# Projection, routing and the first mixture of experts in one program, with the blocks of the mixture listed in two parts

**Profiler page.** The page is one execution under the profiler, slowest core; times in us unless marked ns, Lnnn a source line. Parts: engine busy times, 40 slices in busy tenths (PEclk is TensorE's granted clock), DMA queues, the critical chain, the costliest instruction groups (busy, mean ns, idle before and its releaser), DMA issues. The chain is left out here.

```text
span 2173.2 us, 38786 instructions
## 1 busy us (share of the span) xinstructions
PE 1956.1 (90%) x15941; PEld 1714.1 (79%) x15941; DVE 1277.4 (59%) x1812; ACT 1147.0 (53%) x1249; POOL 433.0 (20%) x319
## 2 busy tenths in 40 slices
PE   4869999999978469999959889859999999999998
PEld 4869999999965269999947767548888888888886
DVE  6799988897756457777767133533424334243342
ACT  4699898887947445555533033234525345253451
POOL 2033222112122312222202301370101101011011
PEclk9979999999989779999979989969999999999999
DMA  6456655553212378888777321153424344243432
GB/s 252 157 205 201 196 186 180 166 174 31 73 51 83 131 232 251 250 248 251 196 241 238 100 78 73 71 156 110 138 97 140 99 123 136 96 140 105 126 107 98
DMA packets 166553, 325.28 MB, mean 150 GB/s; under 512 B 16107, under 2 KB 53099, under 8 KB 162272
## 3 DMA queue, kind: packets, MB, share of 16 engines
q1 hardware_dynamic: 148096, 287.56, 40.2%
q0 software_dynamic: 18336, 35.98, 7.9%
HBM read 227.23 MB, written 104.97 MB: 153 GB/s over the span
## 5 line engine op out<-in xcount | busy, mean ns | idle before, releaser
L795 PE MATMUL attn_acc<-heads_vals,gat_adj 128*128 128x99 bf16 x2048 | 284.8, 209 | 0.0
L2162 DVE TENSOR_TENSOR moe_w_lo<-moe_raw,moe_w_hi 128x2048 fp32r<-128x2048 f32 x64 | 146.8, 2294 | 234.0 <-ACT moe_w_hi L2119 234.0
L793 PE MATMUL attn_acc<-heads_vals,one_x 128*128 128x99 bf16 (+1 forms) x2048 | 239.9, 230 | 12.9 <-DVE one_x L707 9.1
L793 PE MATMUL attn_acc<-heads_vals,heads_mask 128*128 128x99 bf16 (+1 forms) x2048 | 239.2, 230 | 0.0
L2119 ACT CAST moe_w_hi<-moe_raw 128x2048 fp32r<-128x2048 f32 x64 | 122.1, 1908 | 207.1 <-PE moe_y_ps L2087 192.6
L660 ACT ACTIVATE heads_mask<-gat_s_row,heads_big_s 128x2048 fp8e4<-128x2048 f32 x104 | 197.8, 1990 | 31.7 <-PE attn_acc L795 31.7
L793 PEld LDWEIGHTS attn_acc<-heads_vals,one_x 128*128 128x128 fp8e4 x2048 | 197.7, 98 | 14.1 <-issue 13.7
L795 PE MATMUL attn_acc<-heads_vals,attn_below 128*128 128x99 bf16 x2048 | 204.3, 211 | 3.6 <-issue 3.5
L660 ACT ACTIVATE one_x<-gat_s_row,heads_big_s 128x2048 fp8e4<-128x2048 f32 x101 | 192.1, 1990 | 23.4 <-PE attn_acc L795 23.4
L173 PE MATMUL moe_h_ps<-moe_x_hi,moe_w_hi 128*128 128x512 f32 x512 | 200.5, 392 | 1.6 <-DVE moe_x_lo L2167 1.6
L174 PE MATMUL moe_h_ps<-moe_x_lo,moe_w_hi 128*128 128x512 f32 x512 | 200.4, 391 | 0.0
(11 more groups left out here) (360 smaller groups left out, 4760.4 us busy)
## 6 DMA issues: line engine op xcount, KB each, us to landing
moe_raw<-in_L_ffn_W_dram SPq DMA_DIRECT2D x64, 1024.0 KB, 5.2
sent<-all_zeros SPq DMA_DIRECT2D x10, 3084.0 KB
moe_wg<-in_L_ffn_w_gate_dram SPq DMA_DIRECT2D x23, 768.0 KB, 7.7
moe_wu<-in_L_ffn_w_up_dram SPq DMA_DIRECT2D x23, 768.0 KB, 10.0
moe_wd<-in_L_ffn_w_down_dram SPq DMA_DIRECT2D x23, 768.0 KB, 11.3
gat_s_row<-s_rows SPq DMA_DIRECT2D x16, 1024.0 KB, 6.4
sym_a<-in_adj_dram SPq DMA_DIRECT2D x32, 512.0 KB, 5.1
one_seq<-sent SPq DMA_DIRECT2D x23, 514.0 KB, 3.8
```

The costliest lines, as they stand in the source:

```text
L793: mm = pe.matmul(o[:, 0:first], mask[u][:, j, cols], both[:, 0:first], start=(j == 0 and b % 2 == 0), stop=(j == NT - 1), skip_group_check ...
L795: mm = pe.matmul(o[:, 3 * C1:6 * C1], second, both[:, 3 * C1:6 * C1], start=False, stop=(j == NT - 1), skip_group_check=True)
L2162: dve.tensor_tensor(w_lo[n % 2][:], raw[:, n % R], w_hi[n % 2][:], ALU.subtract).then_inc(w_low, 1)
```

**Starting point.**

- time, median of 3 runs: 2171.19 us (2168.92 to 2175.18)
- the profiled execution, its span: 2173.2 us
- PE busy: 1956.1 us (90%)
- VectorE (DVE) busy: 1277.4 us (59%)
- ScalarE (ACT) busy: 1147.0 us (53%)
- GpSimd (POOL) busy: 433.0 us (20%)
- TensorE clock granted, mean: 0.955 of full speed
- 700 to 750 us: PE busy, clock: 27.93 us of 50, 0.79
- 750 to 800 us: PE busy, clock: 21.12 us of 50, 0.66
- 800 to 850 us: PE busy, clock: 50.00 us of 50, 1.00

**Reference program.**

```python
x = x + gat(layernorm(x), adj, W_seq, a1, a2, W_out, b_out)   # 16 heads; ends in elu(hidden @ W_out + b_out)
# second sublayer, on xn = layernorm(x): 8 experts, each token goes to 2
probs = softmax(xn @ gate_w)
weights, chosen = top_k(probs, 2); weights = weights / weights.sum(-1)
cw = (one_hot(chosen, 8) * weights[..., None]).sum(1)
y = einsum('tei,eih->teh', silu(xn @ w_gate[e]) * (xn @ w_up[e]), w_down)   # 512 -> 384 -> 512
x = x + einsum('te,teh->th', cw, y)
x = x + gnn(layernorm(x), adj)                                # third sublayer
x = x + moe_capacity(layernorm(x), ...)                       # fourth: 8 experts, 512 -> 2048 -> 512
```

**Modification.**

- Projection, routing and mixture become one function and one program; the barrier and the clearing of semaphores between them go. Buffers of the projection are shared with the mixture's (the first raw weights lie where W_out and the scores lay, the second ones where x lay, once x is stored).
- Routing goes in four groups of four tiles. The last group's turning, scoring, choosing, ranking and placing happen inside the first two blocks of the mixture.
- The blocks are listed twice: after tile 12 (groups 0 to 2) VectorE lists five full blocks, after tile 16 the other 18. The first five need the sends of the first three groups alone. The last group's eight sends come after block 0's result is given back.
- A row carries both weights and the first expert's number; the second copy of each row goes. For each block VectorE picks the weight by comparing the expert's number, three small operations in place of one.
- The inverse root of the variance is worked out on VectorE from an integer guess and three Newton steps; ScalarE's Sqrt goes.
- The first six blocks stand unrolled, the rest in the loop.

```diff
-ROW = D + 2
+ROW = D + 4
...
-PASSED = [slice(0, 4), slice(4, 8), slice(8, 12), slice(12, 14), slice(14, 16)]
+PASSED = FOURS
 PASSED_OF = [g for g, tiles in enumerate(PASSED) for _ in range(tiles.start, tiles.stop)]
 PLACES = 3
-PASSED_TURN = [16, 28, 40, 46, 52]
-PASSED_SCORE = [21, 33, 45, 49, 54]
-PASSED_BACK = [22, 34, 46, 50, 55]
-PASSED_RANK = [25, 37, 49, 53, 56]
-CHOOSE_IN = [7, 11, 15, 17, 18]
-PLACE_IN = [8, 12, 16, 17, 18]
-STEPS = NT + 3
-
-
-def project_route(nc, k, hid, wide, w, w_in, b_out, x_sb, x_in, isolated, colhalf, colsum, spare, W_r, put_at, table, spill,
-                  block_expert, block_row):
+TURN_ROW_AT = [16, 16, 17, 17, 28, 28, 29, 29, 40, 40, 41, 41, 48, 48, 49, 49]
+PASSED_SCORE = [19, 31, 43, 50]
+PASSED_BACK = [20, 32, 44, 51]
+PASSED_RANK = [22, 34, 46, 52]
+CHOOSE_IN = [6, 10, 14]
+PLACE_IN = [7, 11, 15]
+SENT_AFTER = {0: (3,)}
+LAST_AT = PASSED_RANK[-1]
...
+LISTED = [Listed(2, slice(0, 5)), Listed(3, slice(5, NB0))]
+assert all(2 * P * PASSED[s.group].stop - E * (BR - 1) > BR * (s.blocks.stop - 1) for s in LISTED[:-1])
+LISTED_OF = [i for i, s in enumerate(LISTED) for _ in range(s.blocks.start, s.blocks.stop)]
...
+        raws = [raw_parts(s1_flat, 2) + [wd0[:]], raw_parts(x_flat, 3)]
...
+                for g in range(NG):
+                    if LISTED_BY[g] == 0:
+                        keep(g)
+                sp.wait_ge(listed_s, 1)
+                sp.wait_ge(wo_low, KD)
+                load_weights(0, 0)
+                sp.wait_ge(put[0], sends(0))
+                load_rows(0, 0)
+                load_rows(1, 1)
+                sp.wait_ge(stored[0], spills(0))
+                load_weights(1, 1)
+                for g in range(NG):
+                    if LISTED_BY[g] > 0:
+                        keep(g)
+                for p in range(2, 2 * HEAD + 2):
+                    r = p % 2
+                    if LISTED_OF[p] != LISTED_OF[p - 1]:
+                        sp.wait_ge(listed_s, LISTED_OF[p] + 1)
+                        sp.wait_ge(put[LISTED_OF[p]], sends(LISTED_OF[p]))
+                    sp.wait_ge(w_low, 3 * (p - 1))
+                    sp.wait_ge(turned, p - 1)
+                    sp.wait_ge(told, 2 * (p - 1))
+                    load_rows(p, r)
+                    load_weights(p, r)
...
                 def send(g, q):
                     pool.wait_ge(placed, g + 1)
                     for n in members(PASSED[g]):
-                        row = second(slice(n, n + 1)) if q else wide[:, n:n + 1, 0:ROW]
                         pool.indirect_dma_start(out=table, out_offset=bass.IndirectOffsetOnAxis(ap=put_at[:, q, n:n + 1], axis=0),
-                                                in_=row.rearrange("p t w -> p (t w)"), in_offset=None,
-                                                bounds_check=table.shape[0] - 1, oob_is_err=False).then_inc(put, 16)
+                                                in_=wide[:, n, 0:ROW], in_offset=None, bounds_check=table.shape[0] - 1,
+                                                oob_is_err=False).then_inc(put[LISTED_BY[g]], 16)
...
+                for g in (1, 2):
                     for q in range(TOPK):
                         send(g, q)
-                pool.wait_ge(put, SENT)
+                for p in range(NB0):
+                    give_back(p)
+                    for g in SENT_AFTER.get(p, ()):
+                        for q in range(TOPK):
+                            send(g, q)
...
-                def take_root(g):
-                    act.wait_ge(varied, g + 1)
-                    act.activation(root[:, PASSED[g]], var[:, PASSED[g]], ACT.Sqrt).then_inc(rooted, 1)
...
-                def normalize_second(g):
-                    for tiles in seconds(g):
-                        for n in members(tiles):
-                            act.activation(second(tiles)[:, n - tiles.start, 0:D], x_sb[:, n, :], ACT.Identity, bias=shift[:, n:n + 1],
-                                           scale=rstd[:, n:n + 1]).then_inc(copied_row, 1)
...
+                def step(p, r, at, left):
+                    routing = isinstance(p, int) and PLACES * (NT + p) <= LAST_AT
+                    following = (r + 1) % 2, at(2) + (r + 1) // 2 + 1
+                    gate(p, 0)
+                    if left > 1:
+                        split_w(0, *following)
+                    if routing:
+                        beside(PLACES * (NT + p))
+                    gate(p, 1)
...
-                    newton_rsqrt(ch, rstd[:, tiles], root[:, tiles], var[:, tiles], tn[:, tiles])
+                    ch.link(dve.tensor_scalar(var[:, tiles], mv[:, tiles, 1], EPS, None, ALU.add))
+                    guess, t, value = rstd[:, tiles], tn[:, tiles], var[:, tiles]
+                    ch.link(dve.tensor_scalar(t.bitcast(I32), value.bitcast(I32), 1, None, ALU.logical_shift_right))
+                    ch.link(dve.tensor_scalar(guess.bitcast(I32), t.bitcast(I32), -1.0, float(0x5f3759df), ALU.mult, ALU.add))
+                    for _ in range(3):
+                        ch.link(dve.tensor_tensor(t, guess, guess, ALU.mult))
+                        ch.link(dve.scalar_tensor_tensor(out=t, in0=t, scalar=-0.5, in1=value, op0=ALU.mult, op1=ALU.mult))
+                        ch.link(dve.scalar_tensor_tensor(out=guess, in0=t, scalar=1.5, in1=guess, op0=ALU.add, op1=ALU.mult))
                     dve.scalar_tensor_tensor(out=shift[:, tiles], in0=mv[:, tiles, 0], scalar=-1.0, in1=rstd[:, tiles],
...
+                def list_blocks(i):
+                    blocks, last = LISTED[i].blocks, i == len(LISTED) - 1
+                    n, until = blocks.stop - blocks.start, PASSED[LISTED[i].group].stop
+                    ch.link(dve.scalar_tensor_tensor(out=count[:, :, 0], in0=k.expert_id[:], scalar=-float(N), in1=before_tile[:, until, :],
+                                                     op0=ALU.mult, op1=ALU.add))
+                    edges = k.block_start[:].rearrange("p (a t) -> p a t", a=1) if last else full_edges[:]
+                    ch.link(dve.tensor_tensor(cmp[:], count[:].to_broadcast([P, E, N // BR]),
+                                              edges.to_broadcast([P, E, N // BR]), ALU.is_gt if last else ALU.is_ge))
+                    ch.link(dve.tensor_reduce(full[:, 0, :], cmp[:], AX.X, ALU.add))
+                    ch.link(dve.tensor_tensor(full[:, 0, :], full[:, 0, :], listed[:, 0, 0:E], ALU.subtract))
+                    ch.link(dve.tensor_tensor(summand[:], upto[:], full[:].to_broadcast([P, E, E]), ALU.mult))
+                    ch.link(dve.tensor_reduce(ends[:, 0, 1:], summand[:], AX.X, ALU.add))
...
+                def take_labels(p, r):
+                    rows = x[:, SB * r:SB * r + SB, :]
+                    dve.tensor_tensor(same[:], rows[:, :, D + 1], expert_of[:, bass.ds(p, 1)].to_broadcast([P, SB]),
+                                      ALU.is_equal).then_inc(labelled, 1)
+                    dve.wait_ge(labelled, 2 * p + 1)
+                    dve.tensor_tensor(same[:], same[:], rows[:, :, D + 3], ALU.mult).then_inc(labelled, 1)
+                    dve.wait_ge(labelled, 2 * p + 2)
+                    dve.tensor_tensor(weight[:, r, :], same[:], rows[:, :, D + 2], ALU.add).then_inc(told, 1)
+                    dve.wait_ge(landed, START + p - 1)
...
+                finish(NT - 1)
+                split_w(0, 0, 0)
+                split_w(0, 1, 0)
+                split_x(0)
+                take_stats(NT - 1)
+                scale(NG - 1)
+                split_w(0, 2, 0)
+                take_labels(0, 0)
+                rounds(dve, NB0, 2, step, head=HEAD)
...
+                        if routing and p == 0:
+                            pe.wait_ge(added, NT - KI + m + 1)
+                        if routing and m:
+                            beside(first + m - 1)
...
-                experts_gated(nc, k, block_expert, block_row, wide, sent0, w_gate, w_up, w_down, [total0, extra0])
-                recycle(nc)
```

More of the change, by code:

```diff
@@ L869, in project_route @@
     G = max(g.stop - g.start for g in PASSED)
+    SB = BR // P
+    HEAD = 3
     with ExitStack() as st:
[L871 to L876, removed]
@@ L877, in project_route, with flat, raw_parts @@
-        tile = c.sb("tile", [P, R, D])
-        inv = c.sb("inv", [P, NT, H, 1])
-        e = c.sb("e", [P, R, D])
+        c = Ctx(nc, st, "moe0")
+        def flat(t, first, shape, dt=F32):
+            n = shape[1] * shape[2]
+            return t[:, first:first + n].bitcast(dt).rearrange("p (a b) -> p a b", b=shape[2])
+        def raw_parts(t, n):
+            return [flat(t, n * KD * I0, [P, a, b]) for n, (a, b) in enumerate(shapes[0:n])]
+        shapes = ((KD, I0), (KD, I0), (KI, D))
+        s1_flat, x_flat = s1_row[:].rearrange("p u n -> p (u n)"), x_sb[:].rearrange("p t d -> p (t d)")
@@ new lines, in project_and_mix @@
+        w = s1_row[:, 0, :].rearrange("p (k d) -> p k d", k=KD)
+        wd0 = c.sb("wd0", [P, KI, D])
```

(187 more changed lines are left out.)

469 lines of the change are left out of this document (177 added, 292 removed).

**After the run.** The kernel now needs 0.71% less time.

| | before | after |
|---|---|---|
| median | 2172.08 us (4 runs, 2168.92 to 2175.18) | 2155.83 us (4 runs, 2154.59 to 2160.91) |
| ratio | | 0.9929, 95% interval 0.991 to 0.9947 |
| span of the profiled execution | 2173.2 us | 2152.9 us |
| projection's first transpose | 622.0 us | 618.9 us |
| mixture's first matmul | 780.8 us | 748.7 us |

Faster by 16.2 us, where 32 were forecast. The mixture starts 32 us sooner, and takes 16.5 us longer.

A forecast was written before the change was run, and what follows sets the result against it. TensorE was taken not to limit the seam, but to bound the mixture from block 2 on. An earlier start of 43 us less 11 given back made -32 us, 2139 us, range 2122 to 2157.

The forecast's parts named there:

- ScalarE's relief: Projection's tail: ScalarE loses its root and second normalization, so the tail should end some 8 us earlier, near 717.
- Block 0 starts near 738: Mixture's start: placing near 716, listing 5.2 us, eight sends 10.3 us, then landing to split; 43 us before 780.8.
- The placing was put at 716: Seam before the mixture: group 2 is placed about 716, after the projection's tail ends near 717.
- Landing, row load, turning and split: Seam, behind the eight sends: the last steps before block 0 starts near 738; no separate size stated.
- hiding the weights behind the sends: Seam: first weights load and are split in the sends' shadow, so the 14.5 us wait mostly goes.
- Given back: 8 to 12 us: Blocks 0 and 1: last group's routing, about 4 us TensorE and 13 us VectorE work, stretches block 1 and first splits.
- From block 2 on TensorE bounds the mixture: Mixture from block 2: TensorE stays the limit, so two extra small operations per block cost nothing.
- The strongest rival: All 23 blocks: label operations ahead of the down weights' split hold TensorE 2 us each, 46 us; slower given 0.03.
- the 2174: Whole kernel: about 2174 us if label operations cost 46 us with the gain above; 2180 if the gain is smaller.
- The tail of the projection ends 8 us earlier: Projection's end: the tail, 24 us for two and a half tiles, should end some 8 us earlier, near 717.

**Why the prediction had the direction right and the size wrong.**

**The cause of the gain.** The kernel went from 2172.1 to 2155.8 us because the mixture of experts starts 32 us sooner (748.7 us, 780.8 before; 29 us counted from the projection's first transpose), while it takes 16.5 us longer (330.9 us, 314.4 before). The largest part of the earlier start is that block 0 waits for the first twelve tiles alone: with one list and all routing ahead of the mixture, the mixture started 20.4 us later and took 14.9 us less, and the kernel took 2166.3 us. The other 8.8 us are there in that kernel already, and its trace puts them to loading the first weights beside the sends: the wait for the first splits is 2.4 us in it, 14.5 before, while its last send ends 2.6 us later than before. Putting that load back behind the sends by itself was not tried, and what the removed barrier is worth was not measured. ScalarE's relief is worth something inside the same chain: with square roots (seven table loads in the projection in place of one) and twelve second normalizations put back, the mixture started 5.5 us later and the kernel took 2166.4 us. By medians the last group's place and ScalarE's relief are about 10 us each, with intervals of 5 to 14 and 4 to 14; by the traces they are 5.4 and 5.5, and where the rest lies was not found. The parts were taken out one at a time and need not add up.

**"Block 0 starts near 738": 748.7 measured, the larger error, 10.7 us of start.** This step and the next are where the prediction failed: the mechanism was right, two terms of its sum were too small. The chain was named rightly: placing of the third group (group 2), eight sends, landing, row load, turning, split. The eight sends took 10.3 us from 723.3 to 733.5 as forecast. The placing was put at 716 and ended at 722.5, 6.5 us late. The group's turning had to wait 4.6 us for the normalized rows, and ScalarE, which makes them, itself waited 4.0 us for VectorE, whose thirteen small operations of variance, Newton root and shift took 2.7 us there; TensorE's next matmuls ran at the lower clock (0.43 us apart, 0.23 later); and placing stood behind 2.4 us of another tile's arithmetic on VectorE. "Landing, row load, turning and split", left some 12 us by the forecast, took 15.1: the load of the rows was issued 7.1 us after the last send. Much of that is the new weights' traffic beside the sends: with block 0's weights loaded earlier the rows' load went out at 737.7 instead of 740.7, 2.9 us after the last send, and a send landed in 3.1 us, not 7.4. The prediction counted hiding the weights behind the sends as pure gain; both share the DMA engines, whose share of busy time was 1.01 from 730 to 740 us.

**"Given back: 8 to 12 us": 16.5 measured.** Place and mechanism were right: without any routing of the last group the mixture took 315.7 us, so 15.2 us are that routing. Its TensorE work was 6.7 us of busy time, or 5.8 without overlaps, not 4. On VectorE the prediction set 13 us of work against the free share of a block, and with 4 us for TensorE its 8 to 12 left 4 to 8 for waiting. Measured were 7.5 us of waits and 1.6 of lower clock. Choosing, placing and listing cost 9.0 us (330.9 against 321.9 us with turning and scoring alone), since placing and listing are one piece of 6 us ahead of the gating that TensorE waits for, and behind the 3.6 us wait the clock was lower (0.73 over 790 to 795 us). Moving the listing to the next block moved the wait with it (3.0 us there, the mixture 331.8 us).

**"From block 2 on TensorE bounds the mixture": held.** TensorE was busy 49.9 of 50 us from 800 to 850. The strongest rival, the chained label operations holding TensorE 2 us in each of 23 blocks, did not happen: with them and without the last group's routing the mixture was 1.3 us longer than before in all. Its price was not worked out right either: 2171 us, 46 more and the gain of 32 make 2185; the 2174 sets the 43 us of earlier start against them and leaves out the 11 given back.

**"The tail of the projection ends 8 us earlier": half right.** Its last matmul ended 6.4 us sooner, but 3.1 of them are already there at the projection's first transpose; counted from there it is 3.3. Up to the turning of group 2 nothing was gained (83.8 us after the first transpose, 83.1 before). The gain comes behind it, where ScalarE copies the group's scores: after, 0.04 us behind their matmuls; before, 3.8 us behind them, with an exponential, a table load and the next group's normalization ahead. The timeline of ACT before:

```profile
721.28 0.56 ACT L1013 COPY outp_lgT<-outp_lgT_ps 8x512 f32<-8x512 f32 x1
```

The reason given, ScalarE's relief, bears: with the work put back the last matmul ended 4.4 us later. Part of the 3.3 us can also be that the last tiles' routing left the tail, which was not tested by itself. The Trainium skill, "ScalarE: Activation LUTs", section "What ACT_TABLE_LOAD costs", gives about 1283 ns for a table load and about 1380 ns more for a drain. The trace agrees on the length, 1283 ns, with nine before in the projection up to 727 us, between exponentials and roots (11.5 us), and one after; the drain does not show in it, the exponential behind the load at 701.15 starting 0.02 us after the load's end. The section "Table sets: the hidden batching unit" of the same page of the Trainium skill asks for calls to be batched by set.

**What to carry to other kernels.**

Starting a stage from partial results pays by the distance from the last input that it still needs, so size the chain behind that input (placing, sends, their landing, the load) term by term, and count what you put beside it on the same DMA engines. Work moved into a stage that TensorE fills costs TensorE's share in full, and on a helper engine it is the unbroken piece ahead of what TensorE waits for that matters, not the average room: 3.5 us of listing put there cost 3.0 us of waiting, though VectorE was busy 75% of the time. And count table loads when a tiny activation could leave ScalarE: three square roots of four numbers a lane with their loads, together with a doubled normalization, were worth about as much as starting from tile 12.

**What the runs showed of the hardware that was not expected.**

- Indirect sends of 258 KB slow down beside plain loads: 3.1 to 3.4 us from issue to landing at the seam before, with no weights beside them, 7.4 beside the weights' 2.36 MB, 3.1 with the weights moved away. The last of the three weights landed 12.6 us after its issue beside the sends, 10.1 at the seam before.
- A wait of 3.6 us behind 5 us of full work was followed by a lower clock (1.00 from 780 to 785 us, then 0.93 and 0.73 of full over 5 us each); the twelve matmuls there took 4.4 us instead of 2.8. With the listing a block later a wait of 3.0 us was followed by 0.66.
